# Moving a square root, an addition, x statistics, half of the down-columns and a store by a few images in an attention-and-filter kernel

**Trace summary.** One profiled execution on the slowest core, in us unless ns is written; L12 is line 12 of the kernel. 1 busy time (PEld: TensorE's weight loads), 2 busy tenths in 40 slices (PEclk: granted clock), 3 DMA queues, 4 the chain that ended last, 5 costly groups with the idle time before them and its releaser, 6 DMA issues.

```text
span 13963.9 us, 400145 instructions
## 1 busy us (share of the span) xinstructions
PE 13416.5 (96%) x158560; PEld 11898.8 (85%) x158560; DVE 9455.4 (68%) x23485; ACT 11113.6 (80%) x20736; POOL 9712.0 (70%) x16823
## 2 busy tenths in 40 slices
PE   7999999999999999999999999999999999999999
PEld 6888888888888888888888888888888888888888
DVE  6766666666766666666676666766667666677665
ACT  6887888878888788787888877888778887788877
POOL 5667766677666776666766667667676676766667
PEclk9999999999999999999999999999999999999999
DMA  3244222343223432234322343223432234322342
GB/s 92 78 106 111 77 77 77 103 111 82 76 76 99 111 86 77 75 97 111 91 76 76 91 111 94 75 77 88 110 97 76 76 87 108 101 76 76 84 108 60
DMA packets 1998658, 1242.80 MB, mean 89 GB/s; under 512 B 79748, under 2 KB 1931140, under 8 KB 1996804
## 3 DMA queue, kind: packets, MB, share of 16 engines
q1 hardware_dynamic: 1996804, 1217.21, 33.1%
HBM read 570.85 MB, written 268.44 MB: 60 GB/s over the span
## 4 chain that ended last, share of the span: by engine, by line
PE 71%; DVE 17%; ACT 5%; issue 5%; POOL 1%; DMA 1%; SPq 0%; DVEq 0%; POOLq 0%
PE ps L1150 70%; DVE nblk L870 4%; ACT t L664 2%; DVE t L1046 2%; DVE nrun L874 2%; DVE stc L762 2%; DVE srun L858 2%; DVE mrun L859 2%; DVE pt L864 1%; ACT yb L696 1%; DVE bexp L877 1%; ACT z L679 1%; POOL xn L524 1%; DMA p<-t 1%; ACT v L658 0%
## 5 line engine op out<-in xcount | busy, mean ns | idle before, releaser
L1150 PE MATMUL ps<-dn_t,yb 128*128 128x64 f32 (+1 forms) x32768 | 5079.1, 255 | 0.0
L1150 PEld LDWEIGHTS ps<-dn_t,yb 128*128 128x128 f32 x32768 | 4711.5, 190 | 18.5 <-issue 14.8
L494 POOL TENSOR_SCALAR yb<-yb 128x532 f32<-128x532 f32 x4096 | 2584.4, 631 | 1442.4 <-ACT yb L696 1437.9
L1046 DVE TENSOR_TENSOR t<-ps,t 128x266 f16<-128x266 f32 x4096 | 1755.8, 433 | 2675.8 <-ACT t L664 2675.8
L1150 PE MATMUL ps<-up,xn 128*128 128x266 f16 x12288 | 3274.6, 278 | 244.3 <-DVE t L1046 147.0
L664 ACT ACTIVATE t<-ps 128x266 f16<-128x266 f32 x4096 | 1589.2, 393 | 1751.5 <-PE ps L1150 1694.9
L696 ACT ACTIVATE yb<-ps,bias_b 128x532 f32<-128x532 f32 x4096 | 2860.6, 699 | 39.7 <-PE ps L1150 39.3
L1150 PEld LDWEIGHTS ps<-up,xn 128*128 128x128 f16 x12288 | 1698.5, 139 | 472.0 <-DVE t L1046 290.8
L1150 PE MATMUL ps<-up_a,t 128*128 128x138 f16 x15360 | 2025.4, 222 | 20.2 <-DMA p<-t 15.2
L1150 PE MATMUL ps<-up_b,p 128*128 128x138 f16 x15360 | 2024.1, 223 | 0.0
L486 POOL TENSOR_TENSOR xh<-xh,pt 128x512 f32<-128x512 f32 x992 | 1638.2, 1653 | 316.5 <-DVE pt L905 316.0
(11 more groups left out here) (168 smaller groups left out, 27927.9 us busy)
## 6 DMA issues: line engine op xcount, KB each, us to landing
xc<-in_x SPq DMA_DIRECT2D x512, 512.0 KB, 4.7
xh<-in_x SPq DMA_DIRECT2D x480, 512.0 KB, 5.6
p<-t SPq DMA_DIRECT2D x1920, 128.0 KB, 2.5
out<-xh SPq DMA_DIRECT2D x480, 512.0 KB, 3.2
t<-t SPq DMA_DIRECT2D x960, 128.0 KB, 2.5
xn<-in_x SPq DMA_DIRECT2D x64, 512.0 KB, 5.2
xh<-in_x SPq DMA_DIRECT2D x64, 256.0 KB, 2.9
out<-xh SPq DMA_DIRECT2D x64, 256.0 KB, 2.6
```

Of the source, the lines that this page charges most:

```text
L494: nc.gpsimd.tensor_scalar(v, v, CLAMP, -CLAMP, ALU.min, ALU.max).then_inc(s_yc, 1)
L1046: nc.vector.tensor_tensor(t1[:, par, 1, i, :], ps[:, bank, 0:UP], t1[:, par, 0, i, :], ALU.subtract).then_inc(s_t1, 1)
L1150: return nc.tensor.matmul(o, l, r, start=start, stop=stop, skip_group_check=share)
```

**Timings so far.**

- time, median of 3 (lowest to highest): 13973.6 us (13960.37 to 13974.25)
- profiled execution: its own time, span: 13966.83 us, 13963.9 us
- granted TensorE clock, mean: 0.999 of full speed
- PE busy (matmuls): 13416.5 us, 96% of the span
- DVE busy: 9455.4 us, 68%
- ACT busy: 11113.6 us, 80%
- POOL busy: 9712.0 us, 70%
- DMA: 1242.80 MB moved, mean 89 GB/s
- chain that ended last, by engine: PE 71%, DVE 17%, ACT 5%, issue 5%
- PE weight loads idle, ended by DVE `t` L1046: 290.8 us in 730 waits
- PE matmuls idle, ended by DVE `t` L1046: 147.0 us in 186 waits

**Computes.**

```python
x = x + _L0_conv_ref(_gn(x), Wa, ba, Wb, bb, Wv, bv)      # 8 heads of 64 channels
x = x + _L1_conv_ref(_gn(x), bias, up_filter, down_filter)

def _gn(v, G=32, eps=1e-5):                               # groups of 16 channels
    m, s = mean(g, (2, 3, 4)), var(g, (2, 3, 4))
    return (g - m) / sqrt(s + eps)

def _L0_conv_ref(...):
    A, Bm, V = Wa @ xh + ba, Wb @ xh + bb, Wv @ xh + bv
    G = einsum('bhms,bhns->bhmn', A, softmax(Bm, axis=-1))
    return einsum('bhmn,bhns->bhms', G, softmax(V, axis=2))

def _L1_conv_ref(...):                                    # 12 taps, separable
    y = _upfirdn2d_sep(x, up_filter, 2, 1, PADDING, 4.0)
    y = clip(where(y + bias >= 0, y + bias, (y + bias) * 0.2) * sqrt(2), -256, 256)
    return _upfirdn2d_sep(y, down_filter, 1, 2, (0, 0, 0, 0), 1.0)
```

**Change tried.** Four things move; no operation is added or left out. ScalarE's square root of the group's variance goes from image 7 to image 6 of the odd batches. The two `c_stats` of a batch, together at image 7 before, are taken at images 1 and 7 (odd), 5 and 7 (even) or 3 and 7 (first). The second half's four down-column images, all at image 4 before, are two at image 4 and two, with the remainder, at image 6; the second `add_out` follows from image 5 to image 7. SyncE's store of the output is issued after step 0 of the exchange of the second half instead of before it.

```diff
@@ sync, batch
+                    if after(1):
+                        sp.wait_ge(s_th, IMG * (g + 2))
+                        swap_rows(n, 1 - par, 1, 0)
                     if before(1):
                         sp.wait_ge(s_o, 2 * g + OCREDIT)
                         sp.dma_start(out_row[u, :, bass.ts(j - 1, IMG), :], xh[:, bass.ts(j - 1, IMG), :]).then_inc(s_st[1 - par], 16)
-                    if after(1):
-                        sp.wait_ge(s_th, IMG * (g + 2))
-                        swap_rows(n, 1 - par, 1, 0)
@@ scalar, batch
-                        if i == IMG - 1 and par and after(3):
+                        if i == IMG - 2 and par and after(3):
                             sqrt1(slice(1, 2), j // 2 + 2)
@@ vector, batch
-                        if before(1) and i in (3, 5):
+                        if before(1) and i in (3, 7):
                             add_out(g - 1, j - 1, i // 4, o_ps)
...
-                        if more and after(2) and i == IMG - 1:
+                        when = (3, 7) if first else (1, 7) if par else (5, 7)
+                        if more and after(2) and i in when:
                             dve.wait_ge(s_xc[par], 16 * (XCH // 2 * (u + 1) + j // 2 + 1))
-                            c_stats(2 * j)
-                            c_stats(2 * j + 1)
+                            c_stats(2 * j + when.index(i))
@@ tensor
-                def down_columns(half, bank):
-                    for r in range(HALF):
+                def down_columns(half, bank, images=range(HALF)):
+                    for r in images:
...
-                                down_columns(half, o_ps)
-                                down_remainder(half, o_ps)
+                                down_columns(half, o_ps, range(HALF // (half + 1)))
+                            if i == 6:
+                                down_columns(1, o_ps, range(HALF // 2, HALF))
+                            if i in (2, 6):
+                                down_remainder(i // 4, o_ps)
```

**Outcome.** Run time went down by 1.2%.

The changed kernel took 13,804.74 us (13,800.76 to 13,810.48, 4 runs) against 13,971.44 us before (13,960.37 to 13,974.25, 4 runs): the ratio is 0.9882, with a 95% interval of 0.9865 to 0.99. It is 167 us, or 1.2%, faster, inside the predicted range; the predicted gain was 262 us. The time before is the median of four runs here; it differs from the median of three above by 2 us.

The account below looks back on a forecast made before the run. The prediction took TensorE, busy 96% of the span, as the bound. Gains of 5.0 and 3.2 us make 8.2 us per unit, 262 us over 32 units: 13,974 - 262 = 13,710 us, range 13,630 to 13,850.

Parts of the forecast that it names:

- 0.83 + 0.60 - 0.59 = 0.84 us: Odd-to-even boundary: square-root wait and one statistic leave VectorE's path, the addition enters; 0.84 us less, 6 times, 5.0 us per unit.
- The pause at image 7: Second stage, TensorE: half the down-column group behind image 6's product fills 0.23 us lost in 14 batches, 3.2 us per unit.
- (5.0 + 3.2) us x 32 units: Whole kernel: boundary gain plus image 7 gain, 8.2 us per unit, 262 us over 32 units.
- Moved statistics fit into VectorE's idle time in images 1 and 5: Second stage, images 1 and 5: VectorE has idle time for the moved statistics; no separate size given.
- The store's new place: Store moved behind the exchange: may end TensorE's 0.17 us wait for the exchange; nothing counted for it.
- the feared case: Store delays x load into first half's exchange: 1.2 us late in 14 batches, 14,250 us; slower by over 0.2%: chance 0.07.

**Why the prediction was right in direction and range, and a third of its gain was missing.**

The main cause of the 167 us is the spread of the x statistics. Before, VectorE ran two of them (1.29 us) behind each other at image 7, just where TensorE was waiting for VectorE's next low part, at the boundary from an odd to an even batch. Spreading them, with nothing else changed, made the kernel 104 us faster (13,861.86 against 13,966.05 us); putting them together again in the changed kernel cost 126 us of the 167 (13,930.7 us).

The rest is put down to the square root, in a way that a single removal doesn't show. With the columns put back, so that statistics, square root and store order alone were changed, the kernel took 13,802.19 us, the same as with everything: that is 60 us less than with the statistics alone. Moving the square root took away VectorE's wait of 0.83 us, which the kernel with the statistics alone still has; the distance between the starts of the two low parts at the boundary is 1.92 us against 2.38. (6 x 32 x 0.45 us, from the means, would be 87 us; the step behind image 0 of the even batches gives 27 us of them back, with 1.93 us instead of 1.80.) In the full change the addition fills the same place, and putting only the square root back costs 5 us. Neither the square root nor the store's place was changed alone; TensorE's matmuls waited 15.2 us in all for the exchange in the kernel before, which bounds the store's share.

Point by point:

- *VectorE delays TensorE at the odd-to-even boundary, and the change takes 0.83 + 0.60 - 0.59 = 0.84 us from it, 6 times per unit.* The mechanism and the count are right; the size was 0.61 us (2.94 to 2.33 us in the means). The addition, the vanished wait and the statistic came as computed, within 0.1 us. What failed was the silent assumption that all other steps keep their length: VectorE's one-element product of mean and reciprocal went from 0.16 to 0.44 us. It now starts 0.2 us into GpSimd's clip, and in all 224 cases it ended within 13 ns after that clip. Written so that it reads one tensor instead of two, at the same place, it took 0.21 us and the distance fell from 2.33 to 2.11 us. The missing 0.23 us are 44 us over 6 x 32 boundaries.
- *The pause at image 7, 0.23 us in 14 batches, is filled by half of the down-columns.* Right: image 7's up-row product starts 0.22 us after the matmul ahead of it instead of 0.45, and a batch became 0.25 us shorter (0.45 us less between images 4 and 5, 0.20 us more between 6 and 7). The split gains its 3.5 us per unit, but all of it is given back elsewhere: with the columns and the addition in their old places the kernel took 13,802.19 us, as much as with them moved. The addition takes about 0.4 us at each of 6 boundaries, which the sum did contain, and 1.3 us at the unit's end, which it did not.
- *The sum, (5.0 + 3.2) us x 32 units, stops at the steady batches.* The unit's end is the term that was left out. In the last batch of a unit the addition at image 7 stands behind a low part of the down-rows that comes late, and TensorE needs the addition's bank and result for the last down-columns. TensorE's idle time for the addition rose from 40.2 us in 31 waits to 77.8 us in 63. With the last batch left as it was, the time from a unit's last low part to the next unit's first fell from 184.32 to 183.03 us: 40 us over the kernel, and the very last batch gives 5 us more. The boundary behind batch 13 grew by 0.2 us in the mean, but it scatters by 0.6 us from unit to unit, so that 32 of them don't settle whether it grew.
- *Moved statistics fit into VectorE's idle time in images 1 and 5.* Right: the distances behind image 1 of the odd batches (2.05 us) and behind image 5 of the even ones (1.81 us) are as before.
- *The store's new place is counted as nothing, and its danger is late transfers, 1.2 us in each of 14 batches.* The store doesn't stand ahead of the whole exchange, as the prediction has it there, but between its steps 0 and 1. The transfers came 0.6 us later (in batch 3 the second half's exchange landed 6.3 us after the start of the last low part instead of 5.7), and TensorE's matmuls waited 32.3 us for them instead of 15.2: 17 us in all, where the feared case had 538. The larger danger lay on the other side. With the store in its old place beside the moved addition, the kernel took 14,678.26 us.

262 us were predicted; 44 us at the six boundaries, where the product grew, 44 us for the units' ends, the last one among them, and about 13 us for the other boundaries go off, 9 us more than counted came from the columns; that makes 170, near the 167 measured. All of the large misses lie on one side; the range reached far enough to hold them.

**What to carry to other kernels.**

When several small jobs share one idle place on an engine, ask which of them stands in front of the operation that the bounding engine waits for, and spread them before shortening any. Count a periodic change through to the last period too, where other work stands next to the moved piece and the next stage takes over its buffers. If a moved producer feeds a transfer, look at what stands behind that transfer in its queue: a store in front of an exchange, once it had to wait for the moved addition, let the exchange start 1.5 us later and cost 874 us here.

**What the runs showed of the hardware.**

The one-element product on VectorE waits for GpSimd. In the kernel before 192 of 224 such products took about 0.16 us: they began only 0.1 us before the end of GpSimd's clip, the instruction that limits an image's values to ±256. The other 32 began 0.26 us into the clip and took 0.38 us. In the changed kernel all 224 began 0.2 to 0.26 us into it and took 0.38 to 0.45 us. GpSimd's timeline of the changed kernel at the boundary, beside VectorE's product at 6277.72 that lasts until 6278.16:

```profile
6277.52 0.63 POOL L494 TENSOR_SCALAR yb<-yb 128x532 f32<-128x532 f32 x1
```

The clip ends at 6278.15. The Trainium skill's page "SBUF — State Buffer", section "Who interferes with whom", says that a VectorE instruction with two inputs in SBUF contends with a GpSimd instruction that reads SBUF, because its second input comes through a shared read interface. The trace agrees: the product was held to the end of the clip each time, and in the form with one tensor input it took 0.21 us under a running clip and ended 0.15 us or more before it. With the columns put back it began under another GpSimd instruction, a copy, in 192 of 224 cases, and ended 0.02 us after that one.

The other thing is how far a queue's order reaches. In the kernel with the store put back, a 128 KB exchange step issued right behind a 512 KB store landed 4.1 us after its issue instead of 2.5, and over that run the median landing time of all steps 0 and 2 was 3.5 instead of 2.5 us. In that run the granted clock averaged 0.976 against 0.999, and TensorE's busy share was 93% against 96%; which of the two led to the other stays open.
